# One weight load moved forward in the SyncE queue of a cross-attention kernel

### What is the reference?

```python
q = _heads(hidden_states @ to_q_w)                      # (B, 256, 320) @ (320, 320), 20 heads of 16
h_txt = _sdpa(q, _heads(ehs_txt @ to_k_w), _heads(ehs_txt @ to_v_w))                 # 77 tokens x 512
h_obj = _sdpa(q, _heads(ehs_obj @ to_k_object_w), _heads(ehs_obj @ to_v_object_w))   # 4 tokens
h_oth = _sdpa(q, _heads(ehs_oth @ to_k_others_w), _heads(ehs_oth @ to_v_others_w))   # 4 tokens
h_ip = _sdpa(q, _heads(ehs_ip @ to_k_ip_w), _heads(ehs_ip @ to_v_ip_w))              # 35 tokens
out = _merge(h_txt) + _merge(h_obj) + _merge(h_oth) + _merge(h_ip)
out = out @ to_out_w + to_out_b + residual
```

### What does the change do?

The load of the others' value weights gets the number 532 in place of 604, so SyncE issues it right behind that of the objects.

```diff
 LD_WV_OBJ = ((529,),)
-LD_WV_OTH = ((604,),)
+LD_WV_OTH = ((532,),)
```

### Where does the old version spend its time?

One profiled execution on the slowest core, in us unless ns is written; L12 is line 12 of the kernel. 1 busy time (PEld: TensorE's weight loads), 2 busy tenths in 40 slices (PEclk: granted clock), 3 DMA queues, 4 the chain that ended last, 5 costly groups with the idle time before them and its releaser, 6 DMA issues.

```text
span 203.7 us, 5133 instructions; the slowest of 8 cores (199.4 to 203.7 us)
## 1 busy us (share of the span) xinstructions
PE 180.0 (88%) x1906; PEld 149.8 (74%) x1906; DVE 147.3 (72%) x274; ACT 122.8 (60%) x301; POOL 105.6 (52%) x156
## 2 busy tenths in 40 slices
PE   0059998999999599989989999999999999999973
PEld 0049996999997477866858679786976967788643
DVE  0336171879687836269968999979999979599941
ACT  3448459776126728995893498494784858741320
POOL 0301299905635960457378537849216466743381
PEclk9999999999999969999999999999999999999999
DMA  7899947899898933764767555946455223102423
GB/s 167 232 302 322 320 132 209 219 259 204 218 253 263 240 101 68 226 179 140 223 186 202 137 187 168 204 133 163 151 166 121 76 62 130 42 12 93 132 68 129
DMA packets 25729, 34.82 MB, mean 171 GB/s; under 512 B 3448, under 2 KB 21328, under 8 KB 25680
## 3 DMA queue, kind: packets, MB, share of 16 engines
q1 hardware_dynamic: 24696, 31.91, 56.1%
q10 hardware_dynamic: 1008, 2.58, 4.6%
HBM read 15.55 MB, written 3.85 MB: 95 GB/s over the span
## 4 chain that ended last, share of the span: by engine, by line
PE 60%; DMA 15%; POOL 10%; ACT 6%; DVE 3%; issue 2%; SPq 2%; POOLq 0%; ACTq 0%
PE banks L849 8%; PE banks L680 7%; PE banks L836 7%; PE banks L825 6%; PE banks L862 6%; DMA wk_land<-in_wk 6%; PE banks L800 6%; DMA oth_land<-in_wv 4%; PE banks L771 4%; PE banks L875 3%; PE banks L878 3%; PE banks L775 3%; POOL x_lo L1120 3%; POOL q_rest L1128 2%; DMA xres<-in_x 2%; ACT p_sb L976 2%
## 5 line engine op out<-in xcount | busy, mean ns | idle before, releaser
L1100 DVE TENSOR_TENSOR p_sb<-banks,p_sb 120x512 f32<-120x512 f32 x80 | 49.4, 677 | 4.8 <-PE banks L849 4.7
L1086 DVE TENSOR_REDUCE m_sb<-banks 128x8 f32<-128x616 f32 x80 | 45.8, 613 | 9.5 <-PE banks L800 9.4
L976 ACT ACTIVATE p_sb<-banks 120x512 f32<-120x512 f32 x80 | 43.2, 610 | 6.8 <-PE banks L825 6.0
L1128 POOL TENSOR_TENSOR q_rest<-q_rest,q_part 112x256 f32<-112x256 f32 x24 | 18.6, 782 | 18.7 <-ACT q_rest L942 18.5
L1172 POOL TENSOR_TENSOR att_lo<-t_raw,att_hi 128x256 fp32r<-128x256 f32 x24 | 17.3, 732 | 18.6 <-ACT t_raw L1005 18.2
L825 PE MATMUL banks<-q_stack,k_stack 108*120 108x256 bf16 x160 | 24.7, 276 | 0.1
L800 PE MATMUL banks<-k_stack,q_stack 96*128 96x120 bf16 x320 | 22.2, 219 | 1.8 <-ACT p_sb L976 0.6
L849 PE MATMUL banks<-inv_stack,bcast_sb 96*120 96x256 bf16 x160 | 22.8, 275 | 0.4 <-issue 0.3
L771 PE MATMUL banks<-x_hi,wq_hi 128*112 128x256 f32 x72 | 20.1, 307 | 3.3 <-DVE wq_lo L1036 2.6
L1132 POOL TENSOR_TENSOR q_part<-q_rest,q_part 112x256 bf16<-112x256 f32 x24 | 17.6, 748 | 9.9 <-ACT q_part L946 9.8
L800 PEld LDWEIGHTS banks<-k_stack,q_stack 96*128 96x128 bf16 x320 | 18.3, 99 | 6.0 <-issue 2.3
(11 more groups left out here) (101 smaller groups left out, 401.6 us busy)
## 6 DMA issues: line engine op xcount, KB each, us to landing
q_stack<-q_part SPq DMA_DIRECT2D x48, 168.0 KB, 3.1
xres<-in_x SPq DMA_DIRECT2D x8, 320.0 KB, 3.5
out<-xres SPq DMA_DIRECT2D x8, 320.0 KB, 2.4
x_sb<-in_x_t SPq DMA_DIRECT2D x8, 256.0 KB, 4.0
k_stack<-k_blk SPq DMA_DIRECT2D x24, 78.8 KB, 4.0
k_stack<-k_blk SPq DMA_DIRECT2D x12, 157.5 KB, 3.6
inv_stack<-inv_part SPq DMA_DIRECT2D x24, 64.0 KB, 2.4
q_stack<-m_t SPq DMA_DIRECT2D x8, 168.0 KB, 3.9
```

The costliest lines, as they stand in the source:

```text
L976: nc.scalar.activation(p_pair(n), pair("scores", b, u), ACT.Exp, scale=SCALE).then_inc(exp_done, 1)
L1086: nc.vector.tensor_reduce(dst(first, first + 1), src[:, :, :, at:at + n], AX.X, ALU.max)
L1100: nc.vector.tensor_tensor(p_pair(n), pair("spread", b, u), p_pair(n), ALU.mult).then_inc(p_done, 1)
L1128: nc.gpsimd.tensor_tensor(q_rest[:, c, :], q_rest[:, c, :], q_part[:, b % QP, 0, c, :], ALU.subtract).then_inc(q_left, 1)
```

### What were the times without the change?

| what | before |
|---|---|
| time, median of three | 206.25 us |
| profiled execution, its time | 205.51 us |
| its span on the slowest core (core 6) | 203.7 us |
| spans of cores 0 to 7 | 200.8, 199.4, 200.8, 200.0, 201.8, 203.1, 203.7, 200.6 us |
| busy: TensorE / VectorE / ScalarE / GpSimd | 88% / 72% / 60% / 52% |
| TensorE's wait for `oth_land`, cores 0, 2, 3, 5, 6 | 0.9, 0.3, 0.3, 2.1, 2.2 us |
| longest wait of TensorE for `k_stack` on core 5, from 55 to 85 us | 1.2 us |
| granted clock of core 6, 70 to 73.5 us | 0.67 |

### What was expected?

TensorE was taken to set the pace, with DMA engines nearly full; -2.2 us of old wait and +2.2 us of new wait sum to about nothing on cores 5 and 6, so 206.3 us, range 203.6 to 208.6.

### Did it help?

Run time went up by 1.5%.

The change made the kernel slower: 209.44 us (209.04 to 211.02) against 206.36 us (205.07 to 207.33), four runs each; the ratio is 1.0152, with a 95% interval of 1.0104 to 1.0199.

A forecast was written before the change was run, and what follows sets the result against it.

The forecast's parts named there:

- The wait for the weights goes on every core: TensorE's idle before the small values: gone, 2.2 us on core 6, 2.1 on core 5, 0.3 to 0.9 on cores 0, 2, 3.
- The weights' 640 KB delay the last key copies of batch 1: Before batch 1's maxima: 640 KB goes ahead of the last two key copies, giving TensorE a new wait of about 2.2 us.
- the rival: DMA engines serve queued transfers side by side, key copies hardly delayed: about 203.5 us; faster by over 1% had chance 0.24.
- The last key copy is pushed back by 0.6 us for the issue and 2.6 us for the traffic: Batch 1's last key copy lands near 64.7 us instead of about 61.5, while TensorE is ready at 62.51.
- The sum is about nothing on cores 5 and 6: Whole kernel by core: -2.2 + 2.2 us there; perhaps +1.5 us on cores that waited little and don't set the time.
- credit of 2.2 us: TensorE's wait for the others' value weights before the small values, expected to be saved: 2.2 us on core 6.
- some slow clock behind the old wait: Behind core 6's idle stretch before the small values: part of the slow clock may come back; no size given.
- What else the load passes costs nothing: Copies of batch 2 and the load of x are needed later than 70 us and should cost nothing.

### Why was the prediction wrong?

The main cause of the slowdown is the wait for batch 1's keys. TensorE waits 1.5 to 4.6 us for the last copy, 3.1 on average over the cores, where only one core had waited (1.2 us); behind the longer waits its granted clock falls to the lower level. With the weight load put behind the last key copy of batch 1, but still ahead of the query copies, stores and load of x that it had passed, the kernel took 0.9952 of the time before; with only that one key copy late and the weights at their old place it took 1.0116; the change took 1.0152.

- **The wait for the weights goes on every core: right.** It was up to 2.2 us and is 0 on all eight cores.
- **The weights' 640 KB delay the last key copies of batch 1, and TensorE waits there: right in kind.** With 160 KB in place of 640 KB at that point the mean wait was 0.8 us rather than 3.1, so the rival, that the transfers run side by side and the key copies are hardly delayed, falls. The Trainium skill ("DMA: Bandwidth & Descriptors", "Queues, rings and completion order") says that a DMA engine takes the descriptors of a queue in their order; the trace agrees, in that the last key copy, queued behind both loads, landed 7.99 us after its issue on core 3 and 6.38 us on core 0, against a median of 4.3 us for such copies in this stretch on core 6 before (3.9 to 5.5 us by core).
- **The last key copy is pushed back by 0.6 us for the issue and 2.6 us for the traffic: too small for most cores.** The forecast put the last key copy 9.9 us behind the issue of the objects' weights (64.7 less 54.80). It came after 9.3 us on core 0, but after 11.6 us on core 3 (67.86 less 56.23), and the new wait was 3.1 us on average where 2.2 us had been forecast. One part is that SyncE's next four issues themselves slowed down, from 2.46 to 2.51 us on all cores to 3.0 to 4.2 us on seven of them.
- **The sum is about nothing on cores 5 and 6, and the others, up by perhaps 1.5 us, don't set the time: here the prediction failed.** Its credit of 2.2 us existed on two cores of eight; the others had 0 to 1.0 us to win (the prediction names neither core 4, with 1.0 us, nor cores 1 and 7, with none), but all eight had the new wait to lose. By its own sum cores 1 and 7 would have lost the whole 2.2 us. On core 6, from whose trace the sum was made, it even came out well: 1.5 us of new wait, and a span of 201.5 us after 203.7. But the time is that of the slowest of eight. Cores 1, 2, 3 and 7, with 199.4 to 200.8 us, were given 1.5 us at most; they lengthened by 5.5 to 7.4 us, and core 3 set the time at 207.4.
- **The clock was booked on one side only.** The prediction hoped to get back some slow clock behind the old wait and charged none behind the new one. With 20 extra matmuls, which only keep TensorE at work, put into the new wait, the clock stayed up on all eight cores, and the ratio fell from 1.0152 to 1.0052 (1.0008 to 1.0096). In the four runs of the changed kernel the nine core spans with a mean clock of 0.997 or more are 200.4 to 203.3 us; the 23 others are 204.3 to 209.2 us.
- **What else the load passes costs nothing: right for the change, as far as its waits show.** From 58 to 85 us TensorE waits for no copy but batch 1's keys there, and VectorE for no store of values. With the load behind the last key copy of batch 1 instead, the two stores that it still passed, which the prediction doesn't mention, made VectorE and so TensorE wait, 0.4 to 1.7 us by core.
- **The range ended at 208.6 us, below the measured 209.44**, for these two reasons: the wait was sized on the core that had least to lose, and the clock was left out of it.

### What carries over to other kernels?

Where the DMA engines are nearly full, an early load isn't free: look up which small transfer behind it is awaited next, and put the load behind that one. Here a place 24 numbers further back in the queue, behind key copies of 79 KB each, made 0.9952 out of 1.0152. The next transfers that it still passed, two stores of 160 and 130 KB, then made TensorE wait for 0.9 us on average, as long as the wait for the weights had been. With a time set by the slowest of several cores, write the gain and the cost down for each core: what helps the slowest one and costs most of the others can move the maximum up. And count a wait of 2 to 5 us on TensorE as more than its length, because a part of the work behind it may run at half the clock.

### What did the runs show of the hardware?

- **Issues slow down behind two large loads.** SyncE's four key issues took 2.46 to 2.51 us with one 640 KB load just ahead (2.44 to 2.51 with the second right behind them), 2.45 to 2.53 us with 640 and 160 KB, and 2.5 to 4.2 us with two of 640 KB (2.5 to 4.4 with the matmuls added). The single issues on core 3 took 0.57, 1.15 and 0.82 us. Why they are held back wasn't tried.
- **The clock can fall behind a rather short wait, but doesn't always.** It fell behind a single wait of 2.2 us (core 6 before, 0.88 from 62 to 74 us) and of 2.2 us (core 5 with the late key copy alone, 0.72), and even behind one of 1.7 us (core 6 with the weights right behind batch 1's key copies, 0.64 from 72 to 76 us). It stayed up behind 2.5 us (core 2 with the late key copy) and behind waits of 1.2 and 2.1 us some 9 us apart (core 5 before). Behind the changed kernel's waits of 3.1 us and more it fell on all six cores.
- **A store slows down behind a large load as a key copy does.** Stores of 160 KB issued between 58 and 66 us took 3.7 to 4.9 us by core to land before, and 6.7 to 9.0 us with the weights right behind the key copies.
- **Waits differ between cores that do the same work.** In one execution of the changed kernel the same wait was 1.5 us on core 6 and 4.6 us on core 3, and the load of `oth_land` took 5.8 to 8.7 us by core in the kernel before.
